# A gated graph network on one core: TensorE's program written out turn by turn, the other engines still in a loop

**Profiler page.** One profiled execution on the slowest core, in us unless ns is written; L12 is line 12 of the kernel. 1 busy time (PEld: TensorE's weight loads), 2 busy tenths in 40 slices (PEclk: granted clock), 3 DMA queues, 4 the chain that ended last, 5 costly groups with the idle time before them and its releaser, 6 DMA issues.

```text
span 1151.8 us, 14016 instructions
## 1 busy us (share of the span) xinstructions
PE 1134.1 (98%) x5145; PEld 943.3 (82%) x5145; DVE 777.3 (67%) x1026; ACT 504.7 (44%) x807; POOL 74.8 (6%) x100
## 2 busy tenths in 40 slices
PE   9999999999999999999999999999999999999995
PEld 8888888888887888888887888888888888888884
DVE  6985755757877566585687655756777747556576
ACT  6654444444444444434444444444444444444432
POOL 1000000000303000000022000000030300000004
PEclk9999999999999999999999999999999999999998
DMA  8543614326665253252664742623457546144152
GB/s 294 201 120 118 181 58 127 110 73 183 229 174 196 92 152 110 73 183 88 204 168 133 249 110 73 183 73 110 132 178 207 206 118 183 66 118 113 70 146 74
DMA packets 95116, 163.44 MB, mean 142 GB/s; under 512 B 9542, under 2 KB 27472, under 8 KB 95056
## 3 DMA queue, kind: packets, MB, share of 16 engines
q1 hardware_dynamic: 92720, 154.96, 44.2%
q0 software_dynamic: 2064, 7.35, 1.8%
q10 hardware_dynamic: 272, 0.26, 0.1%
HBM read 117.45 MB, written 12.58 MB: 113 GB/s over the span
## 4 chain that ended last, share of the span: by engine, by line
PE 96%; DVE 2%; DMA 1%; ACT 0%; issue 0%; SPq 0%; POOLq 0%; POOL 0%; DVEq 0%; ACTq 0%
PE slot L494 45%; PE slot L504 37%; PE slot L660 10%; PE slot L528 2%; DMA h_nodes<-in_adj_dram 1%; PE slot L544 0%; DVE node_tiles L954 0%; DVE x_in L957 0%; PE slot L554 0%; DVE rbuf L1035 0%; DVE rbuf L960 0%; DVE adj_sums L954 0%; DVE stats L1083 0%; DVE h_nodes L957 0%; DVE agg L954 0%
## 5 line engine op out<-in xcount | busy, mean ns | idle before, releaser
L504 PE MATMUL slot<-adj_ops,node_tiles 128*128 128x512 f32 x1380 | 320.6, 389 | 1.9 <-ACT rbuf L803 0.8
L504 PEld LDWEIGHTS slot<-adj_ops,node_tiles 128*128 128x128 f32 x1380 | 258.8, 188 | 56.7 <-issue 2.3
L954 DVE TENSOR_TENSOR agg<-rbuf,agg 128x512 fp32r<-128x512 f32 x92 | 59.5, 688 | 134.1 <-ACT agg L712 134.1
L504 PE MATMUL slot<-adj_sums,node_tiles 128*128 128x512 f32 x552 | 128.9, 389 | 0.0
L494 PE MATMUL slot<-node_tiles,u3T_hi 128*128 128x512 f32 x384 | 126.0, 389 | 0.0
L494 PE MATMUL slot<-agg,w4T_hi 128*128 128x512 f32 x384 | 126.0, 389 | 0.0
L494 PE MATMUL slot<-agg,w5T_hi 128*128 128x512 f32 x384 | 126.0, 389 | 0.0
L494 PE MATMUL slot<-agg,dzT_hi 128*128 128x512 f32 x384 | 126.0, 389 | 0.0
L504 PEld LDWEIGHTS slot<-adj_sums,node_tiles 128*128 128x128 f32 x552 | 103.6, 188 | 21.5
L660 PE MATMUL slot<-agg,u5T_hi 128*128 128x512 f32 x368 | 117.0, 389 | 0.0
L1223 DVE TENSOR_TENSOR rbuf<-rbuf,hT 128x1024 f32<-128x1024 f32 x48 | 58.7, 1224 | 80.0 <-ACT rbuf L782 80.0
(11 more groups left out here) (122 smaller groups left out, 1609.5 us busy)
## 6 DMA issues: line engine op xcount, KB each, us to landing
adj_ops<-saved_A SPq DMA_DIRECT2D x45, 2048.0 KB, 10.1
h_nodes<-rbuf SPq DMA_DIRECT2D x368, 64.0 KB, 5.6
x_in<-in_x_dram SPq DMA_DIRECT2D x7, 1024.0 KB, 10.8
hT<-x_res SPq DMA_DIRECT2D x112, 64.0 KB, 2.0
x_res<-in_x_dram SPq DMA_DIRECT2D x7, 1024.0 KB, 5.7
out_dram<-x_res POOLq DMA_DIRECT2D x7, 1024.0 KB, 9.8
saved_A<-adj_ops SPq DMA_DIRECT2D x2, 2048.0 KB, 14.3
weight_rows<-in_L_gnn_w_w_dram SPq DMA_DIRECT2D x3, 512.0 KB, 12.2
```

What stands on the lines that cost most here:

```text
L504: last = nc.tensor.matmul(ps, node[:, low, cols], mov[:, k, :], start=not adds and k == n == 0, stop=k == KC - 1 and n == 2, skip_group_ch ...
L954: return nc.vector.tensor_tensor(dst, src, hi.bitcast(F32), ALU.subtract)
```

**Timings so far.**

- time, median of 3 runs: 1152.94 us (1152.91 to 1153.05)
- the profiled execution: 1153.61 us, span 1151.8 us
- granted clock of TensorE, mean: 0.996
- TensorE matmuls (PE): 1134.1 us busy, 98%
- TensorE weight loads (PEld): 943.3 us busy, 82%
- VectorE (DVE) / ScalarE (ACT): 777.3 us, 67% / 504.7 us, 44%
- the chain that ended last: PE 96%, DVE 2%, DMA 1%
- instruction queues q8 and q14: 46 packets, 0.75 MB; 14 packets, 0.11 MB

**Computes.**

```python
B, N, D, T = 8, 1024, 256, 3          # as the inputs set them; in_mat = out_mat = adj
h = x
for _ in range(T):
    a_in = jnp.einsum('nm,bmd->bnd', in_mat, h)
    a_out = jnp.einsum('nm,bmd->bnd', out_mat, h)
    av = jnp.concatenate([a_in, a_out], axis=-1)
    z = jax.nn.sigmoid(_lin(av, w3_w, w3_b) + _lin(h, u3_w, u3_b))
    r = jax.nn.sigmoid(_lin(av, w4_w, w4_b) + _lin(h, u3_w, u3_b))
    hv = jnp.tanh(_lin(av, w5_w, w5_b) + _lin(r * h, u5_w, u5_b))
    h = (1.0 - z) * h + z * hv
out = _layernorm(x + h, axis=-1)
```

**Change tried.** TensorE's program no longer goes through `turns`. The 24 turns are generated one after the other with the pair's number as a Python integer, so that it has no loop, no register and no jump. The first turn and the last five are generated with the same arguments as before. ScalarE, VectorE and SyncE keep `turns` and its loop; GpSimd had none.

```diff
@@ -703,7 +703,9 @@
                         if a == DT - 1 and t % 2:
                             turned_.then_inc(s_end_T, 1)
 
-            turns(pe, turn)
+            for p in range(PAIRS):
+                for pos in range(POS):
+                    turn(p, pos, first=p == pos == 0, last=p == PAIRS - 1 and pos > 0)
```

**Estimate beforehand.** The prediction took TensorE to bound the kernel and subtracted its two jumps, 1.03 + 0.99 = 2.02 us, from 1152.94 us to get 1150.92 us. It predicted 1150.9 us, between 1150.2 and 1152.0, with 0.72 for within 0.2%.

**Outcome.** About level: a run takes 0.14% less time than it did.

The kernel takes 1151.21 us (median of 22 runs, 1150.3 to 1154.24) where the one before took 1153.07 us (median of 22 runs, 1152.12 to 1154.04) beside it. The ratio is 0.9986, with a 95% interval of 0.998 to 0.9992: 1.86 us, or 0.16% by the medians.

The account below looks back on a forecast made before the run.

Parts of the forecast that it names:

- TensorE bounds the kernel: Whole kernel: TensorE busy 1134.1 of 1151.8 us and 96% of the chain, so only its idle time with operands is winnable.
- the pauses are TensorE's own: At the loop's first jump back: weight load idle 1.18 us with no releaser but issue; ScalarE's candidate ended over 2 us earlier.
- The size, 2.02 us: TensorE's two jumps back in its loop of three passes: 1.03 + 0.99 us go, all on the path setting the end.
- the other engines, which still jump, would give little of it back: At the same jumps: ScalarE stood idle 1.51 us before its candidate, so has time to spare; little gain given back.
- a jump as such costs 1.0 us: TensorE's loop of three passes: each jump back costs 1.03 and 0.99 us, leaving the loop nothing.
- a long straight program might come in too slowly: Rival: TensorE stopped about 1.0 us in each of 18 former loop turns, 1168.9 us; slower by over 0.2%: 0.05.

**Why the prediction was right.**

The main cause is that TensorE's two jumps back to a loop body that it no longer held stopped it for 1.03 and 0.99 us, on the path that sets the end, and that the straight program has no such jump: the two turns went from 47.27 and 47.23 us to 46.24 us each, and the time from 1153.07 to 1151.21 us, ratio 0.9986 (0.998 to 0.9992).

- That TensorE bounds the kernel and that only its pauses with operands at hand could be won: right. Its busy time is 1134.1 us before and 1134.2 us after, and the part of the span from the first gate products to those behind the loop is 2.04 us shorter.
- That the pauses are TensorE's own and not a wait for an operand or for the other engines' jumps: right, and shown. With ScalarE, VectorE and SyncE written out instead and TensorE left in its loop, the kernel took 1153.95 us, no less than the 1153.25 us of the kernel before beside it, and both long turns stayed, at 47.27 and 47.64 us. The profile puts one of the idle times of the matmuls down to ScalarE's candidate, but the one that the first block product waits for had ended over 2 us earlier, and in the straight program, with the same waits, that product began with no gap.
- The size, 2.02 us: right. The medians give 1.86 us, and the interval of the ratio reaches from 0.9 to 2.3 us. The prediction took it as the distance of the long turns over the ordinary one, and not as the idle time alone: of the 1.03 us, 0.78 us was idle. A further 0.16 us was lost overlap: a matmul takes 0.39 us and the next one starts 0.23 us behind it, but behind the old turn's last matmul none started. The second block matmul then came 0.31 us behind the first, which is 0.08 us more; from there on they came at the usual distance.
- That the other engines, which still jump, would give little of it back: right. After the change the two turns are as long as all others.
- That a jump as such costs 1.0 us: this was read too widely. With one turn in TensorE's loop and 17 jumps the kernel took 1151.27 us, and with three turns and five jumps 1151.63 us, as fast as with none, and every turn in the loop took 46.24 us. With nine turns and one jump that turn was 0.80 us longer. The forecast did not suffer, because the loop of before, with six turns, was one whose code had to be brought in again, and that is what costs. The instruction queue tells the two apart: the straight program moved 41 packets and 0.67 MB for 24 turns, about 28 KB a turn. Bodies of one and three turns (28 and 84 KB by that) moved 13 and 17 packets in all, and none from 101.4 to 919.5 us and from 187.8 to 911.2 us, so they were brought in once and used again. The loop of six turns (168 KB) moved 46 and that of nine (251 KB) 44, which is the straight program's 41 for all 24 turns and 2.5 to 3 packets more for each jump.
- That a long straight program might come in too slowly, and cost 18 us: it does not. From the second turn on the distance from one turn to the next is 46.24 us throughout, but for one of 46.27 us and one of 46.23 us.

The Trainium skill, page Runtime: NRT & Kernel Launch, section Instruction fetch mechanics, says that code is brought in ahead in blocks of 16 KiB, that a taken branch stalls when its target is outside the window of code held, and gives 128 KiB for TensorE. The traces agree: 0.67 MB in 41 packets is 16.3 KB each (16384 bytes in the trace), a body of some 84 KB is held, and one of some 168 KB is not. The same section speaks of a window of two pages, which would be 32 KiB; for TensorE the body of three turns, replayed without a pause, contradicts it, and the measurement decides.

Where between three and six turns the limit lies was not tried.

**What to carry to other kernels.**

Where one engine bounds the kernel, compare the distance between equal pieces of its work, pass by pass: a loop's jump shows as one longer turn, with idle time of the weight loads that only issue ends, and its whole price is the distance and not the idle time alone. Before a loop is written out, count its jumps and look at the instruction queue: here the price was about 1.0 us a jump for a body that was not held (0.80 to 1.40 us over five jumps in three kernels) and nothing for a short one. So a shorter loop body won as much as no loop at all, with a third of the code traffic (13 packets for 41).

**What the runs showed of the hardware.**

- A loop whose body TensorE still holds is free: 17 jumps and the register arithmetic of its waits left every turn at 46.24 us, the pace of the straight program.
- Straight code was no slower to bring in than it was used: 41 packets in 1148.8 us, with TensorE 99% busy.
- The price of a jump to code that was not held varied: 1.03 and 0.99 us, 1.03 and 1.40 us with the other engines written out, and 0.80 us in the loop of nine turns. The packets' times in the traces go with it. At all five jumps three packets come close together (the second 3.1 to 3.3 us and the third about 11 us behind the first), where the straight program has one every 20 to 35 us, and TensorE ran again 1.75 to 1.85 us after the first of them had landed. So the price was higher the later that packet came: it landed 0.83 us before the old turn's last matmul began where the jump cost 0.80 us, about 0.6 to 0.7 us before where it cost about 1.0 us, and 0.35 us before where it cost 1.40 us. Which code a packet holds the trace does not say, and no run set the packet's time, so this order is read off and not tested.
